# The gate-weighted sum of two expert outputs, formed on GpSimd instead of VectorE

## The diff under test

The gates of the slot are copied to a small tile. GpSimd multiplies both fetched rows of all four tiles with their gates in one operation of 128x1024 and adds the two products in one of 128x512, both in place in `y`. VectorE adds the result to `x` in one operation of 128x512. GpSimd does its part at the start of `prepare(n, ...)`, ahead of the low part of the context; in the prologue it stands between the first two fetches. The fetch waits for the one addition of VectorE.

```diff
+        gate = sb("gate", [P, TPS, TOP])
...
                 def fetch(n):
 
                     if since(n, 1):
-                        pool.wait_ge(m["summed"], TOP * n)
+                        pool.wait_ge(m["summed"], n)
...
+                def combine(n):
+
+                    pool.wait_ge(m["fetched"], 16 * TPS * TOP * (n + 1))
+                    pool.tensor_tensor(y[:], y[:], gate[:].unsqueeze(3).to_broadcast([P, TPS, TOP, D]), ALU.mult
+                                       ).then_inc(m["weighed"], 1)
+                    pool.wait_ge(m["weighed"], n + 1)
+                    pool.tensor_tensor(y[:, :, 0, :], y[:, :, 0, :], y[:, :, 1, :], ALU.add).then_inc(m["paired"], 1)
+
                 def prepare(n, par):
+                    combine(n)
                     ctx_low(pool, n, par)
...
                 fetch(0)
+                combine(0)
                 fetch(1)
...
                 def note(n):
+                    dve.tensor_copy(gate[:], g.gates[:, bass.ds(n * TPS, TPS), :])
                     dve.tensor_copy(slot_i[:], g.slots[:, bass.ds(n * TPS, TPS), :]).then_inc(m["noted"], 1)
 
-                def combine(n, i):
-
-                    if i == 0:
-                        dve.wait_ge(m["fetched"], 16 * TPS * TOP * (n + 1))
-                    else:
-                        dve.wait_ge(m["summed"], TOP * n + i)
-                    for t in range(TPS):
-                        j = n * TPS + t
-                        ins = dve.scalar_tensor_tensor(out=g.x[:, j, :], in0=y[:, t, i, :], scalar=g.gates[:, j, i:i + 1],
-                                                       in1=g.x[:, j, :], op0=ALU.mult, op1=ALU.add)
-                    ins.then_inc(m["summed"], 1)
+                def combine(n):
+
+                    dve.wait_ge(m["paired"], n + 1)
+                    xs = g.x[:, bass.ds(n * TPS, TPS), :]
+                    dve.tensor_tensor(xs, xs, y[:, :, 0, :], ALU.add).then_inc(m["summed"], 1)
...
-                for i in range(TOP):
-                    combine(0, i)
-                dve.wait_ge(m["summed"], TOP)
+                combine(0)
+                dve.wait_ge(m["summed"], 1)
...
                         if not last:
-                            if i < TOP:
-                                combine(s + 1, i)
                             if i == 1:
-                                dve.wait_ge(m["summed"], TOP * (s + 2))
+                                combine(s + 1)
+                                dve.wait_ge(m["summed"], s + 2)
                                 first_part(s + 1, 1)
```

More of the change, by code:

```diff
@@ L1117, in phase_c @@
         pos = sb("pos", [P, S // 4, HP // 2, BPS])
-        names = ("cleared", "noted", "fenced", "fetched", "summed", "taken", "var", "rooted", "newton",
+        names = ("cleared", "noted", "fenced", "fetched", "weighed", "paired", "summed", "taken", "var", "rooted", "newton",
                  "ctx_loaded", "mask_loaded", "mask_ready", "xn_ready", "xt_done", "xT_hi", "xT_lo", "ctx_hi", "ctx_lo",
```

## What the kernel has to compute

```python
x = x + xattn0(layernorm(x), ctx)                  # linear attention
x = x + ffn0(layernorm(x))                         # sum over the 2 best experts: gate * expert(x)
x = x + xattn1(layernorm(x), ctx, mask)            # softmax attention with relative positions
x = x + ffn1(layernorm(x))
```

## Where the time went without the edit

| | |
|---|---|
| Time, median of 3 runs | 2024.29 us (2019.19 to 2027.74) |
| The profiled execution, its own time | 2027.76 us |
| Span of that execution | 2026.0 us |
| TensorE, busy share of the span | 80% |
| VectorE | 62% |
| ScalarE | 38% |
| GpSimd | 22% |
| 1100 to 1200 us (third phase): TensorE / VectorE / GpSimd busy | 83.37 / 75.25 / 31.75 us |
| Granted TensorE clock there | 0.91 |

### Profiler output for the unedited kernel

How to read it: one execution, slowest core, us unless ns; L and a number is a source line. 1 busy time by engine, 2 the same in 40 slices (tenths; PEclk the granted TensorE clock), 3 DMA queues, 4 the chain that set the end, 5 groups by cost and what they waited for, 6 DMA issues and landing times. The chain is left out here.

```text
span 2026.0 us, 54933 instructions
## 1 busy us (share of the span) xinstructions
PE 1625.5 (80%) x20878; PEld 1283.6 (63%) x20879; DVE 1258.9 (62%) x3872; ACT 766.4 (38%) x1402; POOL 443.5 (22%) x455
## 2 busy tenths in 40 slices
PE   6999966434899992687888887878888499999998
PEld 4787743224898891576777777777777345555554
DVE  4665656563566663576777676877776555555554
ACT  3445421112333330344444443444443244444443
POOL 1000107777100003332333332333310000000000
PEclk9999975556999996798998898999889699999999
DMA  1111122123522225554555454554540100000000
GB/s 42 32 31 33 39 84 81 51 66 93 74 70 68 69 61 106 100 102 86 98 95 101 94 104 87 101 95 94 100 83 13 30 0 11 14 12 10 10 10 16
DMA packets 126822, 124.89 MB, mean 62 GB/s; under 512 B 14324, under 2 KB 97268, under 8 KB 126536
## 3 DMA queue, kind: packets, MB, share of 16 engines
q1 hardware_dynamic: 108968, 99.06, 23.0%
q0 software_dynamic: 9248, 19.25, 4.3%
q10 hardware_dynamic: 8448, 4.20, 0.7%
HBM read 79.25 MB, written 43.19 MB: 60 GB/s over the span
## 5 line engine op out<-in xcount | busy, mean ns | idle before, releaser
L2038 PE MATMUL d_bank<-d_prod,d_w_f 128*128 128x512 f32 x320 | 174.0, 626 | 10.2 <-DVE d_prod L1947 9.2
L1432 DVE TENSOR_TENSOR c_att<-c_bank,c_pos 32x64 f32<-32x64 f32 x512 | 128.0, 250 | 50.4 <-ACT c_pos L1288 22.8
L1818 ACT ACTIVATE d_hid<-d_bank 128x512 f32<-128x512 f32 x160 | 95.0, 594 | 146.7 <-PE d_bank L2031 127.5
L1609 PE MATMUL c_bank<-c_prob,k_posv 128*32 128x32 f32 x4096 | 130.7, 196 | 24.0 <-issue 24.0
L1950 DVE TENSOR_TENSOR d_prod<-d_hid,d_bank 128x512 f32<-128x512 f32 x128 | 87.5, 685 | 96.2 <-ACT d_hid L1818 96.2
L1609 PEld LDWEIGHTS c_bank<-c_prob,k_posv 128*32 128x32 f32 x4096 | 127.7, 113 | 26.2 <-issue 25.1
L977 PE MATMUL e_bank<-w_w,e_hT 128*128 x1152 | 142.8, 278 | 0.2 <-DVE e_hT L934 0.2
L934 DVE TENSOR_SCALAR e_hT<-e_bank,w_b 128x256 f32<-128x256 f32 x288 | 119.3, 477 | 34.6 <-PE e_bank L48 34.6
L46 PE MATMUL d_bank<-d_xT_h,d_w_h 128*128 128x512 f32 x192 | 140.3, 731 | 0.0
L1541 PEld LDWEIGHTS c_bank<-c_q_ops,c_k_ops 96*128 96x128 bf16 x4096 | 126.8, 99 | 20.9 <-issue 10.1
L977 PEld LDWEIGHTS e_bank<-w_w,e_hT 128*128 128x128 f32 x1152 | 137.6, 195 | 0.4 <-issue 0.4
(11 more groups left out here) (361 smaller groups left out, 3826.2 us busy)
## 6 DMA issues: line engine op xcount, KB each, us to landing
c_k_ops<-c_k_parts SPq DMA_DIRECT2D x96, 256.0 KB
c_q_ops<-c_q_parts SPq DMA_DIRECT2D x96, 128.0 KB, 3.5
e_xs<-x_slots SPq DMA_DIRECT2D x72, 128.0 KB, 2.1
y_slots<-e_y SPq DMA_DIRECT2D x72, 128.0 KB, 1.9
c_k_parts<-c_k_p SPq DMA_DIRECT2D x16, 512.0 KB
a_ctx_f<-in_ctxT SPq DMA_DIRECT2D x16, 256.0 KB, 2.8
x<-in_x SPq DMA_DIRECT2D x16, 256.0 KB, 3.0
w_w<-in_w SPq DMA_DIRECT2D x16, 256.0 KB, 5.7
```

The lines of the kernel that those rows point to most:

```text
L1432: ins = dve.tensor_tensor(att[k * SQ:(k + 1) * SQ, bs, t], out[:, k // 2, :, t], pos[u * SQ:(u + 1) * SQ, :, k, bs].rearrange("p t b -> p ...
L1609: ins = pe.matmul(out, posv[:, at:at + 2 * DP], prob[:, i::2, :, t, :], start=t % QT == 0 and i == 0, stop=i == 1, skip_group_check=True)
L1818: act.activation(hid[:, u % 2, :], ps_h[u % 2][:], ACT.Tanh if u < SC else ACT.Gelu, scale=0.5 if u < SC else 1.0).then_inc(m["hid_ready"], 1)
L2038: pe.matmul(ps_out[par][:], w_f[:, at:at + D], prod[:, b, :], start=u == 0, stop=u == UNITS - 1).then_inc(m["prod_free"], 1)
```

## On the chip

Run time went up by 0.71%.

| | before | after |
|---|---|---|
| Time, median | 2026.01 us (4 runs, 2019.19 to 2031.25) | 2045.76 us (4 runs, 2043.38 to 2046.19) |
| Ratio, after to before | | 1.0071, 95% interval 1.0042 to 1.0100 |
| The profiled execution, its own time | 2027.76 us | 2045.78 us |
| Span of that execution | 2026.0 us | 2043.8 us |

The kernel became slower by about 0.7%. One execution of a later run (operand tiles moved alone), 2575.98 us at a mean granted clock of 0.546, was in a slow state and is left out of its ratio.

The account below looks back on a forecast made before the run. In the third phase TensorE was taken to set the pace for most of a slot, fed in its second half by VectorE's maxima. 4 + 1.5 - 3, about 2.5 us, within the noise, gave 2027 us, range 2014 to 2043.

Parts of the forecast that it names:

- VectorE's saving shows almost nowhere in the time: Third phase's sixteen slots: VectorE saves some 1.9 us each, 30 us over the kernel; perhaps 3 us shows in the time.
- GpSimd holds up VectorE's maxima, 4 us in all: Group 5 of a slot: GpSimd's multiplication delays VectorE 0.7 to 0.9 us, TensorE some 0.5; about half the slots hide it.
- The start of the phase costs 1.5 us: Third phase's start, nothing overlapping: 2.15 + 1.16 + 0.69 us and two handoffs replace 2.76 us, once.
- The sum: 4 + 1.5 - 3, about 2.5 us: Whole kernel: 4 us for held-up maxima plus 1.5 at the phase's start minus 3 of VectorE's saving, within the noise.
- The 3 us of idle time at the starts of half the slots: Next slot's start: TensorE anyway idles some 3 us in about half of the slots, which hides the delay from GpSimd.

## Afterwards

### Why the prediction was right or wrong

The main cause of the measured loss is not the moved work. The change adds a small tile, the gates of a slot, 32 bytes a partition, ahead of the third phase's other tiles; the tiles that the DMA writes with the operands of the scores then start 32 bytes past a multiple of 256 bytes instead of at one, and the packets of their loads take longer. With that tile added to the kernel before and used by nothing, the time rose by 0.65% (0.42 to 0.88%), of the 0.71% (0.42 to 1.00%) that the change costs; with a tile of 256 bytes in its place it did not rise (0.03%, -0.21 to 0.26%); with only the operand tiles and those behind them moved by 32 bytes it rose by 0.84% (0.57 to 1.12%). With the new tile allocated last, so that no other tile moves, the change costs 0.32% (0.13 to 0.52%): that is the moved work. The two parts add up to more than 0.71%, within their intervals. The mean 1024-byte packet of the third phase took 73.8 ns before, 80.1 after, 79.8 with the unused tile, 81.7 with the operand tiles moved and 73.0 with the tile of 256 bytes.

The Trainium skill, page "DMA: Bandwidth & Descriptors", section "How a descriptor splits into AXI transactions", has a rule for this: a descriptor is split into transactions of 256 bytes, each of which must start at a 256-byte boundary, so that one which starts off a boundary has its first transaction start at the boundary below. By this rule, as an estimate, 1024 bytes that start at 32 take five transactions instead of four. The traces agree in direction, by 8 to 11% a packet. The page puts the rule in terms of what a transaction reads; here it is the written side that moved, so the number of transactions stays an estimate.

The prediction forecast no change, 2027 us with a range of 2014 to 2043, and put a chance of 0.24 on slower by over 0.5%. The measured median, 2045.76 us, is slower and just above the range, which was drawn around a median of 2024.29 us; on that median the ratio of 1.0071 gives 2038.7 us, inside it. That the time lies so near is owed to the width of the range and not to the sum, which lacked the largest term. Point by point:

- *VectorE's saving shows almost nowhere in the time.* It saves 18.6 us of busy time. The prediction reckoned with 30: it took eight multiply-adds of 345 ns for 2.76 us, but they overlap, and the row that it read has 25.0 us for 88 of them, 2.27 us for eight. The change without GpSimd's operations, with all of the saving, took 1.0065 of before, the same as the unused tile alone (1.0065). The saving is worth nothing that these runs can resolve; whether it is worth the 3 us that were granted or nothing, they cannot tell. That almost none of it reaches the time holds.
- *GpSimd holds up VectorE's maxima, 4 us in all.* It does: the operation of VectorE that negates the maxima of a group took up to 1.05 us instead of 0.17. The forecast of 0.7 to 0.9 us a slot was too high for most: 0.3 to 0.4 us in ten of thirteen, partly because the multiplication took 1.89 us and not 2.15. TensorE's wait for these values over the phase rose from 11.2 to 15.0 us, 3.8 us, so the term is about right, but by luck: that is some 0.2 us in each of the sixteen slots, where 0.5 us was forecast and half of it taken for hidden. The Trainium skill, page "SBUF — State Buffer", section "SBUF: two separate sides", says that the port pair which these two engines share is an exclusive lock: of an operation of GpSimd and one of VectorE that needs the pair, the later blocks until the other's whole instruction is done. The trace agrees, as in twelve of thirteen slots the operation ended 0.03 us after GpSimd's multiplication.
- *The start of the phase costs 1.5 us.* The traces show 1.64 us. Two sizes were wrong and nearly cancel: the multiply-adds took 2.31 us and not 2.76, the multiplication 1.90 us and not 2.15. With only the first sum on GpSimd the kernel took 1.0069 of before, within the interval of the unused tile's 1.0065, so no more than that is to be seen.
- *The sum: 4 + 1.5 - 3, about 2.5 us.* What the moved work costs is measured by the change with its tile allocated last: 0.32% (0.13 to 0.52%), 2.6 to 10.6 us of 2030. The forecast lies just under the lower edge; a saving worth nothing would bring it to 5.5, inside it. GpSimd's operations added to the kernel before, with tiles of their own, took 1.0093 of before, against 1.0065 for the unused tile alone, which points the same way, but the intervals overlap.
- *The step that failed* is the one that was not taken: the sum counted instructions and waits and held the loads to be as before, so it put the place of the tiles at nothing. The unused tile alone shows 0.65%, about 13 us of 2030, five times the whole sum.
- *The 3 us of idle time at the starts of half the slots were read as slack that hides costs.* That reading was wrong too. Most of it is TensorE's jump back to the head of its loop: in the trace before five jumps took 4.2 to 6.1 us each, and the operands had landed 2.8 to 5.0 us before the scores that follow them. By the order of the program the jump comes behind the waits of its slot, so it moves with a delay and need not hide it; no run tests this.

How slower packets become 10 to 18 us stays open. TensorE's idle time ahead of the scores, where it waits for the loads, was 40.6 us before, 42.8 after, 43.3 with the unused tile, 43.7 with the operand tiles moved, 42.2 with the tile of 256 bytes and 36.6 with the change's tile last. That is 2 to 3 us of the 10 to 18 by which the spans of the three displaced kernels are longer. Of the rise of 2.2 us from before to after none stands where a landing came last: it was 21.2 us there in both, and 24.1 and 22.7 us with the two 32-byte displacements, but 23.6 with the tile of 256 bytes as well. Another part shows in TensorE's busy time: the same 20878 matmuls took 1625.5 us before and 1622.2 with the tile of 256 bytes, but 1635.9 after, 1630.1 with the unused tile and 1628.3 with the operand tiles moved, at a mean granted clock of 0.881 to 0.883 instead of 0.889 and 0.886. The clock does not sort the kernels by itself, as the change with its tile last also had 0.881. So the place of the tiles is shown as the cause, and slower packets go with it in every kernel with displaced tiles; the way from these to the end of the kernel is not shown.

### What to carry to other kernels

A tile that is added also moves every tile allocated behind it: look where the tiles that a DMA writes start, modulo 256 bytes, before and after, and put small new tiles last. An idle time that no wait explains is not always a wait for data: see whether the engine's jump at the end of a loop stands in it. Before the work of a change is blamed or praised, run the kernel before with the change's allocations alone; here that one control explained what four runs of the work itself could not. When all parts of a change are as slow as the whole, look for what they share and not for what they do.

### What the runs showed of the hardware that had not been expected

- A displacement of 32 bytes of the written tiles makes packets of 1024 bytes 8 to 11% longer (73.8 ns against 79.8 to 82.1, 775 to 1600 us); those of 2048 bytes took 182.3 ns before and 183.6 to 187.9 in the runs with displaced tiles. One of 256 bytes makes neither longer (73.0 and 182.1 ns).
- TensorE's jump back to the head of a loop took 4.2 to 6.1 us five times in the trace before, where the jumps of the other engines took less than 0.1 us.
- GpSimd multiplied 128x1024 elements with a broadcast gate in 1.89 us, where its subtractions of the same size take 2.15 us; its addition of 128x512 took 1.29 us, where its subtractions of the same size take 1.16 us (queries) and 1.27 us (context).
